# A wide unread TensorE product behind the router products of a one-core encoder layer

### What is the reference?

```python
h = tok(x)                                   # patches @ W + b, layer norm
h = h + attn(layernorm(h))                   # 16 heads, _bitlinear(out, w_o) at the end
x2 = layernorm(h)
logits = x2 @ gate_w.T + gate_b              # the router: 256 -> 8
vals, idx = top_k(softmax(logits), 2)
h_e = relu(x2 @ w1[e] + b1[e])               # 256 -> 1024
h = h + sum_e gate[e] * (h_e @ w2[e] + b2[e])
```

### What was edited?

A step `fill` is added: one product of the bf16 identity with the 512 columns of the bf16 output weights `TO`, into bank 4 of PSUM, which nothing reads afterwards. Three such steps follow `mix15`, and one follows each of `logit0` to `logit12`. The first one waits until the last V tile has been read from the bank. Nothing waits for `s_filled`.

```diff
-    oturn5 probs15 out4 mix15 oturn6 logit0 oturn7 out5 rturn1 rturn2 mean3 rturn3 rturn4 dev3 logit1 logit2 logit3 oturn8 out6 oturn9
-    logit4 out7 out8 oturn10 out9 out10 oturn11 rturn5 out11 rturn6 logit5 rturn7 logit6 oturn12 rturn8 logit7 out12 oturn13 rturn9
-    logit8 oturn14 out13 logit9 oturn15 rturn10 out14 out15 rturn11 logit10 rturn12 logit11 rturn13 logit12 rturn14 logit13 logit14
+    oturn5 probs15 out4 mix15 fill0 fill1 fill2 oturn6 logit0 fill3 oturn7 out5 rturn1 rturn2 mean3 rturn3 rturn4 dev3 logit1 fill4 logit2 fill5 logit3 fill6 oturn8 out6 oturn9
+    logit4 fill7 out7 out8 oturn10 out9 out10 oturn11 rturn5 out11 rturn6 logit5 fill8 rturn7 logit6 fill9 oturn12 rturn8 logit7 fill10 out12 oturn13 rturn9
+    logit8 fill11 oturn14 out13 logit9 fill12 oturn15 rturn10 out14 out15 rturn11 logit10 fill13 rturn12 logit11 fill14 rturn13 logit12 fill15 rturn14 logit13 logit14
     rturn15 logit15""".split()
...
+            def fill(n):
+
+                if n == 0:
+                    pe.wait_ge(s_v_spread, TILES)
+                mm(PS[4][:, :], IDB[:, :], TO[:, :, :].rearrange("p k c -> p (k c)"), start=True, stop=True).then_inc(s_filled, 1)
```

More of the change, by code:

```diff
@@ L353, in build @@
         s_warmed = sem("warmed")
+        s_filled = sem("filled")
         s_tables_known = sem("tables_known")
@@ L593, in logits @@
                 last.then_inc(s_logits_made, 1)
-            follow(PE_ORDER, {"d": batch_var, "s": scale_layouts, "mean": out_mean, "dev": out_dev, "oturn": turn_out, "out": project_out,
+            def fill(n):
+                if n == 0:
+                    pe.wait_ge(s_v_spread, TILES)
+                mm(PS[4][:, :], IDB[:, :], TO[:, :, :].rearrange("p k c -> p (k c)"), start=True, stop=True).then_inc(s_filled, 1)
+            follow(PE_ORDER, {"fill": fill, "d": batch_var, "s": scale_layouts, "mean": out_mean, "dev": out_dev, "oturn": turn_out, "out": project_out,
                               "rturn": turn_rows, "logit": logits,
```

### What did one profiled run look like?

The page is one execution under the profiler, slowest core; times in us unless marked ns, Lnnn a source line. Parts: engine busy times, 40 slices in busy tenths (PEclk is TensorE's granted clock), DMA queues, the critical chain, the costliest instruction groups (busy, mean ns, idle before and its releaser), DMA issues.

```text
span 502.0 us, 12254 instructions
## 1 busy us (share of the span) xinstructions
PE 426.2 (85%) x4068; PEld 382.1 (76%) x4069; DVE 244.4 (49%) x642; ACT 197.3 (39%) x573; POOL 231.4 (46%) x283
## 2 busy tenths in 40 slices
PE   5996777687888920499999999999999999999991
PEld 4885555576665920399999999999999999999990
DVE  1799999968986759632222322332232223222310
ACT  1003678778965440004343244234423432343230
POOL 1025756748521203633455546555554555455522
PEclk9999579989985555689999999999999999999997
DMA  8549900000009069410211122121212211211210
GB/s 305 173 134 399 376 5 3 3 3 5 1 24 354 2 202 285 132 31 12 44 30 29 32 42 34 32 39 33 31 25 42 42 27 31 42 31 29 30 19 0
DMA packets 25181, 39.08 MB, mean 78 GB/s; under 512 B 3228, under 2 KB 19228, under 8 KB 24892
## 3 DMA queue, kind: packets, MB, share of 16 engines
q1 hardware_dynamic: 18044, 29.85, 17.6%
q0 software_dynamic: 7104, 8.79, 10.5%
HBM read 30.63 MB, written 8.91 MB: 79 GB/s over the span
## 4 chain that ended last, share of the span: by engine, by line
PE 62%; DVE 10%; issue 2%; ACT 2%; POOL 2%; DMA 1%; POOLq 0%; DVEq 0%; ACTq 0%
PE PS L640 26%; PE PS L648 25%; PE PS L592 2%; PE PS L629 2%; PE PS L618 2%; PE PS L584 1%; PE PS L541 1%; POOL X L844 1%; ACT X L690 1%; PE PS L573 1%; DVE ST L903 1%; DVE W L1049 1%; DVE X L1196 1%; PE PS L612 1%; DVE X L1060 1%
## 5 line engine op out<-in xcount | busy, mean ns | idle before, releaser
L640 PEld LDWEIGHTS PS<-XGT,H 128*128 128x128 f32 x1184 | 137.9, 192 | 3.4 <-issue 1.6
L640 PE MATMUL PS<-XGT,H 128*128 128x128 f32 x1184 | 138.3, 275 | 1.2 <-ACT XGT L758 1.2
L862 POOL DMA_INDIRECT out<-Y,SIDX x37 | 85.2, 2302 | 106.5 <-issue 85.5
L1215 DVE TENSOR_TENSOR Y<-PS,B 128x256 f32<-128x256 f32 x37 | 15.7, 425 | 165.5 <-PE PS L648 165.5
L758 ACT ACTIVATE XGT<-PS 128x256 f32<-128x256 f32 x37 | 14.2, 383 | 190.7 <-PE PS L629 190.7
L648 PE MATMUL PS<-W,HT 128*128 x304 | 68.8, 379 | 0.0
L648 PE MATMUL PS<-W,QI 128*128 x288 | 65.2, 379 | 0.0
L648 PEld LDWEIGHTS PS<-W,HT 128*128 128x128 f32 x304 | 56.4, 190 | 6.9
L1223 DVE COPY H<-W 128x2048 f32 x37 | 45.3, 1227 | 32.6 <-PE PS L640 21.1
L648 PEld LDWEIGHTS PS<-W,QI 128*128 128x128 f32 x288 | 53.4, 190 | 6.5
L853 POOL DMA_INDIRECT XG<-normed_rows,SIDX x37 | 38.6, 1042 | 29.6 <-POOL SIDX L850 29.6
(11 more groups left out here) (167 smaller groups left out, 524.9 us busy)
## 6 DMA issues: line engine op xcount, KB each, us to landing
W<-in_w SPq DMA_DIRECT2D x16, 1024.0 KB, 11.5
W<-in_xp SPq DMA_DIRECT2D x16, 320.0 KB, 2.9
normed_rows<-X SPq DMA_DIRECT2D x4, 512.0 KB, 3.1
out<-H SPq DMA_DIRECT2D x4, 480.0 KB, 7.6
W<-in_attn_w SPq DMA_DIRECT2D x1, 1024.0 KB, 8.8
B<-in_b SPq DMA_DIRECT2D x1, 1024.0 KB, 20.1
W<-in_wt SPq DMA_DIRECT2D x1, 640.0 KB, 3.8
XG<-normed_rows,SIDX POOLq DMA_INDIRECT x37, 2.8
```

The source lines that it names most:

```text
L640: last = mm(psH[u][half][:, h, :], WB[:, u, k, c:c + P], XGT[:, u, k, :], start=k == 0, stop=k == KC - 1)
L862: pool.indirect_dma_start(out_rows, bass.IndirectOffsetOnAxis(ap=SIDX[:, 1, u:u + 1], axis=0), Y[:, u, :], None, bounds_check=B * NP - 1, ...
```

### How fast was the old version?

| | |
|---|---|
| time, median of 3 runs | 502.11 us (501.47 to 503.47) |
| the profiled execution: time, span | 503.77 us, 502.0 us |
| PE busy | 426.2 us, 85% of the span |
| DVE busy | 244.4 us, 49% |
| ACT busy | 197.3 us, 39% |
| chain that ended last, PE's share | 62% |
| chain, lines 640 and 648 (experts) | 26% and 25% |

### Did it help?

Change in run time: +0.56%.

The change made the kernel slower: 506.15 us (median of 20 executions, 501.35 to 507.55) against 502.7 us (500.91 to 503.87). The ratio is 1.0056, with an interval of 1.0036 to 1.0077, so 1.8 to 3.9 us were lost. The profiled execution took 506.86 us, 505.0 us of it in the span.

What follows compares the result with a forecast made beforehand. The prediction took TensorE at its low clock as the bound; with the clock held, 2.4 us of VectorE waits and about 1 us ahead of them shift the work 3 to 3.5 us forward, giving 499.0 us, range 496.5 to 505.0.

Steps and rivals of the forecast that it cites:

- TensorE at the low clock sets the pace here: Where the change acts, TensorE limits the pace: clock lost at 151 us, 1.2 GHz after, busy without a break by 166 us.
- the first four fillings lie in the gaps before 152 us: After the last mixing: the first four of sixteen added products fall where TensorE waits anyway.
- the wide products keep the clock up through most of the stretch: From the last mixing through the router: clock mostly held, a router product taking about 0.33 instead of 0.65 us.
- The cost of a filling: Per added 512-column product on TensorE: about 0.43 us at low clock, 0.21 us at full; 6.9 or 3.4 us in all.
- The gain if the clock held: VectorE's two end waits mostly vanish, 2.4 us, work ahead about 1 us sooner; norming, router, tables 3 to 3.5 us earlier.
- The other side: One filling between 155 and 162 us is too little, clock falls, eight fillings add 3.4 us: about 505.5 us; slower 0.2.

### Why was the prediction wrong?

The main cause of the loss: the fillings, products of 512 columns that nothing reads, do not stand in the waits in which TensorE loses its clock, so it fell to 1.2 GHz at 151 us all the same. Each filling behind a router product then took 0.44 us of a TensorE that had no time to spare. In the profiled execution the way from the last mixing to the last router product was 3.92 us longer than before; the median rose from 502.7 to 506.15 us. The waits are those between the four turns of the new residual rows, here in the timeline of TensorE in the kernel before (start and length in us; the last bracket is the wait ahead of the instruction and what ended it):

```profile
148.94 0.41 PE L584 MATMUL PS<-CO,H 128*128 128x128 f32 x2 [0.34 <-ACT XQT L741]
149.91 0.41 PE L584 MATMUL PS<-CO,H 128*128 128x128 f32 x2 [0.56 <-ACT XT L746]
...
150.89 0.41 PE L584 MATMUL PS<-CO,H 128*128 128x128 f32 x2 [0.25 <-ACT XT L746]
151.86 0.66 PE L584 MATMUL PS<-CO,H 128*128 128x128 f32 x2 [0.57 <-ACT XT L746]
```

- **That TensorE at the low clock sets the pace here: right.** With sixteen more fillings in TensorE's waits the clock stayed full, the same stretch was 4.01 us shorter than before the change, and the kernel took 499.01 us.
- **That the first four fillings lie in the gaps before 152 us, at no cost: wrong.** Three stand directly behind the last mixing, where TensorE had its next turn ready (146.89 us in the kernel before, with no idle time ahead of it), and the fourth ahead of another turn. A wait of 0.49 us ahead of the first router product took up 0.30 us of them; together the four put the first of the turned rows 0.56 us back. The waits shown above come after them, where TensorE waits up to 0.57 us each time for ScalarE to empty the one PSUM bank. There the change put nothing.
- **That the wide products keep the clock up through most of the stretch: the step that failed.** The forecast reasoned from the sum of the products and not from their place in the list. With the sixteen moved into waits of TensorE, two of them behind each of the four turns, the clock stayed full to 171 us and the kernel took 499.64 us; with every filling of the change doubled at its own place the clock fell within the same turns and the kernel took 508.33 us. The Trainium skill's page "TensorE: Matmul & The Clock Gate" (Part 1: The HAM clock gate, under "What's actually happening") says that "the default state is throttled, and activity releases the throttle". The traces agree at the four turns: the clock is 1.00 throughout where their waits are filled, and falls to 0.50 among them where they are not. They also show that being busy was not enough: in the kernel before TensorE was busy from 162 to 174 us at 0.50.
- **The cost of a filling, 0.43 us at the low clock and 0.21 us by estimate at full clock: right for the product, too high for the path.** It took 0.44 and 0.23 us on the chain that ended last. Part of that was given back, as the turn behind each of the last three shortened from 0.53 to 0.43 us; the last six delayed TensorE by 0.34 to 0.39 us each, 2.2 us in all.
- **The gain if the clock held, 3 to 3.5 us and 499.0 us: right in mechanism, but for another kernel.** With sixteen more products in TensorE's waits the router product took 0.35 us and its filling 0.23 us, VectorE's last wait of 1.25 us fell to 0.29 us, and the time was 499.01 us. Of the 4.01 us in its trace 1.4 us were gained by the turn that starts at 162.77 us and 2.6 us behind it; the forecast had put about 1 us and 2.4 us there.
- **The other side, that the clock falls and eight fillings cost 3.4 us, about 505.5 us: this is near what came, but the clock was lost one step earlier.** It was to fall again between 155 and 162 us; it fell at 151 us, before twelve of the sixteen fillings, and in the profiled execution it was up for 3.5 us from 161 us instead. Nor was it the last eight alone: in that execution TensorE was 1.90 us late before them. In the medians the share of each half is less clear: with the last eight alone the kernel took 1.7 us more than before (0.8 to 2.6), with the first eight alone 0.45 us more, which can't be told from none. The range ended at 505.0 us, below that case.

What is not settled: the eight products behind the four turns were not run without the eight others in later waits, so whether those eight alone hold the clock beyond 155 us stays open. The clock of each kernel is known from one profiled execution; the medians fit it.

### What carries over to other kernels?

In this kernel a product that is run only for TensorE's clock paid where TensorE waits while the clock is still full; behind work that already fills the engine, at the low clock, it was a cost. Find the place in the timeline: the last short waits before the granted clock falls, and what each is long enough for (here two products, 0.23 us each by the chain, in a wait of 0.56 us). Once the clock holds, check the chain: here 16 products in the waits were enough, and 16 more behind the router products made no difference that the intervals show.

### What did the runs show of the hardware?

- A TensorE that is busy without a break need not get its clock back. From 162 to 174 us of the kernel before it had an instruction at nearly every moment (11.99 of 12 us) and stayed at 0.50. With the late eight fillings alone one execution rose at 168.7 us, and with all sixteen doubled one rose at 173.4 us.
- No long idle time was needed to lose the clock: between 146 and 152 us of the kernel before the longest wait was 0.57 us, and the clock fell at 151 us. In the kernel after it fell a second time, at 164.6 us, when TensorE was busy again: 0.41 and 0.38 us of the two us from 161 us on, then 0.87 us of the next and all of the one in which it fell.
- Executions of one kernel differ by more than what some of these changes are worth. The kernel after ranged over 6.2 us (501.35 to 507.55). With sixteen fillings added to it in the waits the range was 0.44 us in four executions (498.74 to 499.18), but with those sixteen alone it was 3.9 us in six (496.92 to 500.8). That rises and falls of the clock make the spread is not shown, since only the profiled executions have a trace.
